# Splitting the score and value-product matmuls of a windowed-attention layer into two halves of four head pairs

### What is the reference?

```python
def local_attention(q, k, v):                    # w = 32: a window sees itself and the one before
    ...
    sim = jnp.einsum('bhwie,bhwje->bhwij', bq, bk2) * QK_SCALE        # scores: 32 x 64 per window and head
    sim = jnp.where(mask, -jnp.finfo(sim.dtype).max, sim)
    attn = jax.nn.softmax(sim, -1)
    out = jnp.einsum('bhwij,bhwje->bhwie', attn, bv2)                 # value product
    return out.reshape(b, h, n, d)

def attn_layer(x, Wqkv, qs, ksc, Wo):
    q, k, v = jnp.split(x @ Wqkv, 3, -1)
    q = l2norm(q) * qs
    k = l2norm(k) * ksc
    ...                                          # rotary tables on q and k
    return local_attention(q, k, v)... @ Wo

def ffn_layer(x, g, bln, W1, b1, W2, b2):
    hg = layernorm(x) * g + bln @ W1 + b1        # cut
    a, gate = jnp.split(hg, 2, -1)
    return a * jax.nn.gelu(gate, approximate=False) @ W2 + b2
...                                              # per layer: x = attn(x) + x; x = ffn(shift_tokens(x)) + x
```

### Which lines change?

The scores of pairs 0 to 3 stay ahead of the slot's first projection, those of pairs 4 to 7 go behind it. The value product of pairs 0 to 3 moves forward, to behind the first transposes of the attention output and ahead of the second v projection; pairs 4 to 7 stay where the whole product stood. The wait on the OB banks (`gtd` or `onorm`) moves forward with the first half. Work and instructions are otherwise the same.

```diff
-            def scores(i, t):
-
-                for q in range(PAIRS):
+            def scores(i, t, pairs):
+
+                for q in pairs:
...
-                last.then_inc(s_mm, 1)
-
-            def product(i, t):
-
-                g = NT * i + t
-                pe.wait_ge(pt_ev, 2 * g + 2)
-                wait(pe, vp_ld[t % 2], vp_count(i, t))
-                for q in range(PAIRS):
+                if pairs[-1] == PAIRS - 1:
+                    last.then_inc(s_mm, 1)
+
+            def product(i, t, pairs):
+
+                g = NT * i + t
+                pe.wait_ge(pt_ev, 2 * g + 1 + pairs[0] // 4)
+                if pairs[0] == 0:
+                    wait(pe, vp_ld[t % 2], vp_count(i, t))
+                for q in pairs:
...
-                last.then_inc(o_mm, 1)
+                if pairs[-1] == PAIRS - 1:
+                    last.then_inc(o_mm, 1)
...
                     if live(i, t, 2) and j == 0:
                         mask_scores(*lagged(i, t, 2))
-                        scores(*lagged(i, t, 2))
+                        scores(*lagged(i, t, 2), (0, 1, 2, 3))
                     if fed:
                         project(i, t, j)
+                    if live(i, t, 2) and j == 0:
+                        scores(*lagged(i, t, 2), (4, 5, 6, 7))
...
                     if j == 1 and live(i, t, 4):
                         turn_o(*lagged(i, t, 4), 0, live(i, t, 3))
+                    if j == 1 and live(i, t, 3):
+
+                        if ffn and t >= 1:
+                            wait(pe, gtd, 3 * (i - 2) + t)
+                        else:
+                            wait(pe, onorm, 2 * (g - 4) + 2)
+                        product(*lagged(i, t, 3), (0, 1, 2, 3))
                     if live(i, t, 2):
                         project_v(*lagged(i, t, 2), j, fed, before[j])
                 if live(i, t, 4):
                     turn_o(*lagged(i, t, 4), 1, live(i, t, 3))
-
-
                 if live(i, t, 3):
-
-                    if ffn and t >= 1:
-                        wait(pe, gtd, 3 * (i - 2) + t)
-                    else:
-                        wait(pe, onorm, 2 * (g - 4) + 2)
-                    product(*lagged(i, t, 3))
+                    product(*lagged(i, t, 3), (4, 5, 6, 7))
```

### Where does the old version spend its time?

How to read it: one execution, slowest core, us unless ns; L and a number is a source line. 1 busy time by engine, 2 the same in 40 slices (tenths; PEclk the granted TensorE clock), 3 DMA queues, 4 the chain that set the end, 5 groups by cost and what they waited for, 6 DMA issues and landing times. The chain is left out here.

```text
span 2359.1 us, 82239 instructions
## 1 busy us (share of the span) xinstructions
PE 2076.6 (88%) x33762; PEld 1411.9 (60%) x33762; DVE 1868.4 (79%) x4335; ACT 1419.5 (60%) x2938; POOL 1211.5 (51%) x1174
## 2 busy tenths in 40 slices
PE   3999999948899998999889999989999889998984
PEld 2556656525666665666666666656666666666663
DVE  7467686668888887888887888878888888888872
ACT  1465665424567665666656666666666666666654
POOL 0486876655555544555444555545445454545430
PEclk8699999979999999999999999999999999999998
DMA  3200000002322223222232322232222322222221
GB/s 106 73 1 1 1 1 1 1 3 69 95 67 67 63 60 104 56 64 60 59 104 60 76 64 58 58 100 70 63 66 62 102 69 58 60 63 74 60 58 41
DMA packets 116059, 136.83 MB, mean 58 GB/s; under 512 B 50388, under 2 KB 63064, under 8 KB 114920
## 3 DMA queue, kind: packets, MB, share of 16 engines
q1 hardware_dynamic: 115688, 131.58, 21.0%
HBM read 23.87 MB, written 1.09 MB: 11 GB/s over the span
## 5 line engine op out<-in xcount | busy, mean ns | idle before, releaser
L1418 POOL TENSOR_TENSOR b_qk<-b_qk,b_rn 128x512 f32<-128x512 f32 x384 | 388.6, 1044 | 551.0 <-DVE b_rn L183 551.0
L1409 POOL TENSOR_TENSOR b_qk<-b_rot 128x512 f32<-128x512 f32 x384 | 488.1, 1276 | 323.8 <-DVE b_rot L1259 321.8
L1259 DVE TENSOR_TENSOR b_rot<-bank,tab 128x1024 f32<-128x1024 f32 x384 | 466.2, 1223 | 205.9 <-ACT b_sq L1143 201.8
L921 PE MATMUL bank<-W,b_xT 128*128 128x512 f32 x768 | 419.8, 629 | 67.4 <-DVE y L1342 39.4
L1143 ACT ACTIVATE b_sq<-bank 128x512 f32<-128x512 f32 x384 | 229.9, 599 | 312.7 <-PE bank L921 311.6
L527 POOL TENSOR_SCALAR pr<-pr,rinv 128x128 f32<-128x128 f32 (+3 forms) x256 | 273.3, 1087 | 132.8 <-DVE rinv L729 131.8
L935 PEld LDWEIGHTS bank<-ident,b_qk 128*128 128x128 f32 x1536 | 195.0, 143 | 204.5 <-issue 181.6
L935 PE MATMUL bank<-ident,b_qk 128*128 128x128 f32 x1536 | 235.4, 277 | 9.7 <-POOL b_qk L1418 9.3
L1268 DVE TENSOR_REDUCE b_ssq<-b_sq 128x16 f32<-128x1024 f32 x192 | 224.2, 1208 | 0.0
L1021 PE MATMUL bank<-W,b_oT 128*128 128x128 f32 x1536 | 213.3, 286 | 6.4 <-issue 5.5
L679 ACT ACTIVATE pr<-pr,negm 128x128 f32<-128x128 f32 (+3 forms) x256 | 143.9, 562 | 118.4 <-DVE negm L710 114.5
(11 more groups left out here) (152 smaller groups left out, 3677.3 us busy)
## 6 DMA issues: line engine op xcount, KB each, us to landing
b_vp<-b_v SPq DMA_DIRECT2D x576, 128.0 KB
b_vp<-b_v SPq DMA_DIRECT2D x336, 64.0 KB
W<-in_L_ffn_Wqkv SPq DMA_DIRECT2D x6, 1536.0 KB, 8.2
bias<-bias_rows SPq DMA_DIRECT2D x4, 1024.0 KB, 10.1
W<-in_L_ffn_Wo SPq DMA_DIRECT2D x6, 512.0 KB, 7.9
b_xs<-y SPq DMA_DIRECT2D x24, 128.0 KB
b_xs<-y SPq DMA_DIRECT2D x24, 127.0 KB
WF<-b_next_WF SPq DMA_DIRECT2D x5, 537.0 KB, 3.6
```

What stands on the lines that cost most here:

```text
L921: pe.matmul(PJ[j % 2][:, :], xT[:, t * P:(t + 1) * P], cols(W, i, WSZ, O_QKV + 512 * j, 512), start=True, stop=True).then_inc(qk_mm, 1)
L1259: dve.tensor_tensor(rot2[:, j % 2, :, :].rearrange("p k (h d) -> p k h d", d=DH), PJ[j % 2][:, :].rearrange("p (h d) -> p h d", d=DH).unsq ...
L1409: pool.tensor_tensor(halves(qk[:, t % 2, j, :]), halves(rot2[:, j % 2, 0, :]), halves(rot2[:, j % 2, 1, :])[:, :, ::-1, :], ALU.add).then_ ...
L1418: pool.tensor_tensor(half, half, scale, ALU.mult).then_inc(normd, 1)
```

### What were the times without the change?

| what | value |
|---|---|
| time, median of 3 (lowest to highest) | 2361.51 us (2350.88 to 2362.03) |
| the profiled execution's own time | 2361.25 us |
| its span in the profile | 2359.1 us |
| TensorE matmuls busy (PE) | 2076.6 us, 88% |
| TensorE weight loads busy (PEld) | 1411.9 us, 60% |
| VectorE busy (DVE) | 1868.4 us, 79% |
| ScalarE busy (ACT) | 1419.5 us, 60% |
| GpSimd busy (POOL) | 1211.5 us, 51% |
| value products (L1010), 12288 matmuls | 155.5 us busy, 52.1 us idle before them |
| scores (L995), 12288 matmuls | 161.6 us busy, 29.3 us idle before them |
| from 1300 to 1600 us: PE, DVE busy | 270.67 us, 254.90 us |

### What happened to the run time?

New time over old: 1.0149, so slower.

The changed kernel took 2393.42 us (median of 4, 2385.34 to 2395.99) against 2361.77 us (median of 4) of the kernel before: a ratio of 1.0149, 95% interval 1.0116 to 1.0182. That is 31.65 us more, within the range and the way of the 2369 us that was named, though four times the 8 us by which that lay above the kernel before.

What follows compares the result with a forecast made beforehand. The prediction took TensorE, nearly full, and VectorE, close behind, to bound the layers in one loop. Its terms, -30 + 35 + 12 = +17 us, were rounded down to +8 for overlapping waits: 2369 us, range 2325 to 2400 us.

Steps and rivals of the forecast that it cites:

- TensorE and VectorE sit in one loop, first projection to next first projection: In the layers: first projection, squares and rotations, residual addition, next first projection; TensorE nearly full, VectorE close behind; no size given.
- The sum is +17, rounded down to +8 because the waits overlap: 2369 us: Whole kernel: -30 us of stalls, +35 us for moved scores, +12 us for the gating wait; slower by over 0.5% had chance 0.38.
- the discount of 9 us: Whole kernel: the forecast's rounding from +17 us down to +8 us, on the claim that the waits overlap.
- the gain (-30 + 12 = -18 us with the gating wait): Small matmuls: 30 us fewer stalls counted, with 12 us lost as the value product's first half waits for the gating.
- the loss (+35 us): Half of the scores behind the first projection: 35 slots at 0.85 us, 30 us, with perhaps 5 more close slots.
- The bursts of small matmuls outrun their instructions; spreading them takes away more than half of 77 us of stalls: Before scores and value products: 77.2 us idle with no releaser; some 45 us would go, of which 30 us counted.
- The scores behind the projection cost 35 x 0.85 us and 5 more, 35 us: Half of the scores behind the first projection delays later projections 0.85 us in 35 slots that already waited for the addition.
- The first half of the product waits 0.3 us for the gating, 12 us: Value product's first half, ahead of the second v projection: 0.3 us in 72 of 96 slots, 22 us, 12 counted.
- The strongest way to the other side: the stalls vanish whole and the new waits hide, 2320 us: Before small matmuls: 77 us less, 35 back, new waits hidden in instruction arrival; faster by over 0.5% had chance 0.36.

### Why it became slower, and what of the prediction held

**The main cause.** The change made the kernel 31.65 us slower (2393.42 against 2361.77 us) because it put the second half of the score matmuls between the first and second projection of each slot. There they delay the second to fourth projections by 0.94 us (the second started 2.31 instead of 1.37 us after the first). VectorE can't finish a slot without them: its rotations wait for the projections (through ScalarE's squares of them), sums, norms and the residual addition follow without a pause, and the next slot's first projection waits for that addition. So the delay goes round the loop once per slot. In the slots without a feed-forward piece and in those with its second piece the period went from 17.5 to 18.4 us, in those with its first from 19.3 to 20.1 us. Three runs show that it is the place and not the split. With only the value product split the kernel took 2331.36 us, and adding the scores' split of the change makes that 2393.42, 62 us more (measured apart, with the kernel before at 2359.87 and 2361.77 us). With nothing split and all scores behind the first projection it took 2504.68 us. With scores and products both split, but the score halves before the first projection, it took 2341.6 us, faster than the kernel before (2353.21 us beside it). This last run also rules out that the loss is TensorE's longer busy time, 2116.0 us after and 2076.6 before: it has 2112.9 us of it. So the change is the sum of a gain from the product's split, 28.5 us, and a loss from the scores' place, 62 us, of which 31.65 us remained.

**"TensorE and VectorE sit in one loop, first projection to next first projection": right.** This is what the change hit, and it set the sign.

**"The sum is +17, rounded down to +8 because the waits overlap: 2369 us": too small, and the discount of 9 us had no working.** The two parts measured, -28.5 and +62 us, add up to 33.5 us, and together they made 31.65: next to nothing overlapped. The direction was hardly forecast either, with a chance of 0.38 for slower against 0.36 for faster. That it came out is partly luck, as both terms were off: the gain (-30 + 12 = -18 us with the gating wait) and the loss (+35 us) were each taken too small.

**"The bursts of small matmuls outrun their instructions; spreading them takes away more than half of 77 us of stalls": right in kind, too cautious in size.** They fell to 2.1 us. With the product alone split the stalls before it were gone and those before the scores fell from 27.1 to 16.5 us, and the kernel was 28.5 us faster than before; that is the net of the split's gain and its own costs, where the sum had 30 us for both splits. With the gap between the product's halves reduced to four transposes, 40.4 us of stalls stood before the two small groups. No row names what ends these waits, but the trace shows it to be the supply of instructions. The instruction queue (packets, MB, share) is the same in every kernel here, but for 0.9% in one:

```profile
q8 instruction: 271, 4.44, 0.8%
```

TensorE has 69,403 records (matmuls, weight loads and what its sequencer does), which is 271 times 256 and 27 more, so these packets of 16.4 KB are its instructions, 256 in each. Number the records in order of start: all 63 unexplained waits before small matmuls in the kernel before (77.2 us) stand at one place of such a stretch of 256, at record 193 or 194 of it, and so do all 194 of the six other kernels from 560 us on. And each of the 257 ended 1.20 to 1.62 us after the transfer of a packet had ended, where only 6% of the layers' time lies at that distance behind one. So TensorE stood at the border of a block until a packet had come, and about 1.4 us more. Why about one border in four had such a wait and most others had none, no run here isolates. The Trainium skill, in "Runtime: NRT & Kernel Launch", section "Instruction fetch mechanics", states that instructions are fetched ahead in order in blocks of 16 KiB, 256 instructions, and that crossing a block is mostly hidden. The profile agrees on the blocks (271 instruction packets moved 4.44 MB, 16.4 KB each); a whole small group is 128 matmul and 128 weight-load records, one block. The second statement doesn't hold for such bursts: 63 crossings cost 77.2 us here.

**"The scores behind the projection cost 35 x 0.85 us and 5 more, 35 us": right mechanism, term too small by almost half.** The runs show 62 us, whether the product is split (2331.36 to 2393.42) or whole (2359.87 to 2422.25, of which a part is a lower clock). The step that failed is the count of slots. Only the 35 that showed a wait for the addition before were charged. But in the others of the three kinds the stall had merely hidden the loop: when it went, TensorE came to the loop's limit there as well. With the product alone split 48 slots waited for the addition, and after the change 70. An estimate from these rows: 70 x 0.92 us, the growth of the loop's period (17.48 to 18.41 us in the mean of two kinds of slots), comes to 64 us. The delay was slightly too small too, 0.94 us where half of the scores' duration, 0.85, was taken.

**"The first half of the product waits 0.3 us for the gating, 12 us": the wait is there, 13.5 us in 66 places, but its price is shown only in part, about 5 us.** With the scores whole and the first half of the product moved behind the second v projection, the wait was gone and the time the same, 2331.53 against 2331.36 us; stalls that came back, 40.4 us of them against 17.8, went against the gain. In the slots with the feed-forward's contraction, which TensorE bounds, the median fell from 19.44 to 19.19 us, 5 us over 21 of them. In slots that wait for the addition the gating wait should cost nothing, for the addition ends later still.

**What the prediction left out.** More changes between small and large matmuls make TensorE's own work longer. Without its waits and at full clock a slot of the kernel before held 15.15, 17.06, 16.44 or 18.98 us of TensorE's time (medians; the kinds are no feed-forward piece, first, second, third with the contraction), and one of the changed kernel 0.42, 0.47, 0.38 and 0.47 us more; over 90 slots that is 39 us, the growth of the busy time. The change puts four more changes of matmul size into a slot. With all scores behind the first projection and nothing split there are no more than before, and the four medians were the old ones within 0.02 us. One part of it can be read from the timeline: the first projection holds its place for 1.03 us when score matmuls follow it, and for 0.93 us when transposes do. The Trainium skill, "TensorEngine Tiling (Array Packing)", section "Key Properties", states that changing the tiling mode drains TensorE. The trace agrees so far as an added change goes with about 0.1 us. This is why the slots that TensorE bounds, freed of their stalls, became no shorter (median 19.65 after, 19.54 before).

**"The strongest way to the other side: the stalls vanish whole and the new waits hide, 2320 us": half of it came.** The stalls did vanish. What comes after them was the loop, and the change had just made it longer; with the product alone split, and so without the moved scores, the kernel took 2331.36 us.

### What carries over to other kernels?

Before work is moved into a gap, follow the loop round: an engine that is 88% busy with stalls may be held by a loop through another engine whose period is only just shorter, and the shortest slots of a kind, not those that show a wait, give that period. Work between the start of such a loop and its last request to the other engine can cost its whole duration each time, as here (0.94 us per slot); the same work between that request and the loop's closing wait can hide in that wait, as it nearly did with the halves ahead of the first projection. Split long bursts of tiny matmuls where the trace shows unexplained idle time within them, but keep the pieces on the free side. And where a wait has no releaser, number the engine's records: waits that all stand at one place of 256 are waits for instructions.

### What did the runs show of the hardware that was not expected?

- A burst of 128 records of small matmuls can be stopped in its middle with nothing to wait for (up to 3.7 us before the value product in the kernel before), and 64 at a time with 1.0 to 1.4 us of other work between them ran through: 0.6 us of such idle time before value products and 1.5 us before scores from 560 us on.
- These stops came at one place of every 256 of TensorE's records, all 257 of them in the seven kernels, and ended 1.20 to 1.62 us after an instruction packet's transfer had ended. In the kernel before they cost 77.2 us.
- Waits of about 2 us were at times followed by TensorE at 1.2 GHz. With the scores alone split, after a wait of 1.98 us the granted clock was 0.55 over the next 3.8 us, and a projection took 2.02 instead of 1.10 us; in the changed kernel the granted clock fell after nine of its 21 waits of 1.8 to 2.3 us for the addition, to 0.57 to 0.70 over the next 3.8 us, and stayed 1.00 after the others; a wait of 2.21 us was followed by 1.10 us for the projection, one of 2.22 us by 1.35. So a loop that makes such waits can cost more than the waits: this is part of the 62 us of the scores alone split and of the 145 us of all scores behind the projection. How much of either, no run here isolates.
